# Query bias by a one-row product, late loads moved back, first statistics moved, in a two-layer gated cross-attention kernel

## The edit

The query bias was loaded as a column per partition (three loads of 32 partitions by 4 elements) and added by ScalarE and VectorE while they evicted the products. Now it is loaded as a row, three times into one partition, and a second product per group (one row of weights by a row of ones broadcast over 448 columns) adds it in PSUM. Of the loads, the value weights get a semaphore of their own, the head table goes from ScalarE's queue to SyncE's, and the value bias, output weights and feed-forward bias go behind the second batch's key copies. The first batch's statistics are taken ahead of the key splits, the second batch's are taken at the end of the first batch's round, directly ahead of the third's; GpSimd's powers follow. ScalarE runs one small activation before its first eviction.

```diff
-        b3q, at = carve(at, (G0,))
+        b3q, at = carve(at, (G0, 3, 32))
@@ VectorE: prepare_a
                     copy_queries(at.next(2))
+                    if at.first:
+                        stats_a(at.next())
+                        dve.wait_ge(w_in, 6 * SEG)
                     stats_a(at.next(2))
@@ VectorE: start
+            stats_a(batch_a_of(0))
             for j in range(NJ):
                 k_lo_a(batch_a_of(0), j, bank_of(3 + j))
             for g in range(G0):
                 dve.wait_ge(q_hi_done, g + 1)
-                tick(dve.scalar_tensor_tensor(out=qs[64:96, g].rearrange("p b q -> p (b q)"),
-                                              in0=q_bank[g][64:96, 0:448], scalar=b3q[64:96, g:g + 1],
-                                              in1=qs[64:96, g].rearrange("p b q -> p (b q)"),
-                                              op0=ALU.add, op1=ALU.subtract), "q_split")
+                low = qs[64:96, g].rearrange("p b q -> p (b q)")
+                tick(dve.tensor_tensor(low, q_bank[g][64:96, 0:448], low, ALU.subtract), "q_split")
...
             copy_queries(batch_a_of(0))
-            stats_a(batch_a_of(0))
-            dve.wait_ge(w_in, 7 * SEG)
-            stats_a(batch_a_of(1))
             maxima(batch_a_of(0), 0, 4)
@@ SyncE
+            for r in range(3):
+                sp.dma_start(b3q[0:1, :, r, :], b0q.rearrange("(a g d) -> a g d", a=1, g=G0)).then_inc(wq_in, SEG)
+            sp.dma_start(w0[:, 2, :], w0v).then_inc(wv0_in, SEG)
+            sp.dma_start(table[:], tables).then_inc(tab_in, SEG)
             load_ctx_a(batch_a_of(1))
-            for k, w in enumerate((w0v, w0o)):
-                sp.dma_start(w0[:, 2 + k, :], w).then_inc(w_in, SEG)
-            sp.dma_start(cols[:, 2:3], ...).then_inc(w_in, SEG)        # b0v
-            for t in range(NF):
-                sp.dma_start(cols[:, 3 + t:4 + t], ...).then_inc(w_in, SEG)   # f0b1
...
             stack_keys(batch_a_of(1))
+            (the loads of b0v, w0o and f0b1 that stood above)
@@ GpSimd
                     if what == "W":
+                        if b.first:
+                            power_c(b.next())
                         if left == 2:
                             power_c(b.next(2))
...
             power_c(batch_a_of(0))
-            power_c(batch_a_of(1))
@@ TensorE
                 if kind == "V" and b.first:
-                    pe.wait_ge(w_in, 7 * SEG)
+                    pe.wait_ge(wv0_in, SEG)
...
                         pe.matmul(q_bank[g][0:96, 0:448], w3q[:, g].rearrange("p r d -> p (r d)"), nrm_t[:],
-                                  start=True, stop=True).then_inc(pe_part, 1)
+                                  start=True, stop=False)
+                        pe.matmul(q_bank[g][0:96, 0:448].rearrange("p (a b) -> p a b", a=4),
+                                  b3q[0:1, g].rearrange("p r d -> p (r d)"),
+                                  ones[0:1, 0:112].unsqueeze(1).broadcast_to([1, 4, 112]),
+                                  start=False, stop=True).then_inc(pe_part, 1)
@@ ScalarE
-            act.dma_start(table[:], tables).then_inc(tab_in, SEG)
...
-            for r in range(3):
-                act.dma_start(b3q[32 * r:32 * r + 32], b0q.rearrange("(g p) -> p g", g=G0),
-                              allow_slow_non_contiguous=True).then_inc(wq_in, SEG)
+            act.wait_ge(const_set, 3)
+            act.activation(tg[:, 0:1], ones[:, 0:1], ACT.Copy)
...
-                    act.wait_ge(wq_in, 6 * SEG)
                     for g in range(G0):
                         act.wait_ge(pe_part, part[f"q{g}"])
                         act.activation(qs[0:96, g].rearrange("p b q -> p (b q)"), q_bank[g][0:96, 0:448],
-                                       ACT.Identity, bias=b3q[0:96, g:g + 1]).then_inc(q_hi_done, 1)
+                                       ACT.Copy).then_inc(q_hi_done, 1)
```

More of the change, by code:

```diff
@@ L280, in build @@
         ks_0 = [sem(f"ks_0{g}") for g in range(G0)]
-        wq_in, wk0_in = sem("wq_in"), sem("wk0_in")
+        wq_in, wk0_in, wv0_in = sem("wq_in"), sem("wk0_in"), sem("wv0_in")
         ctx_c = [sem(f"ctx_c{s}") for s in range(2)]
@@ L728, in _ @@
                   .then_inc(ctx_0[j], SEG)
+            for r in range(3):
+                sp.dma_start(b3q[0:1, :, r, :], b0q.rearrange("(a g d) -> a g d", a=1, g=G0)).then_inc(wq_in, SEG)
+            sp.dma_start(w0[:, 2, :], w0v).then_inc(wv0_in, SEG)
+            sp.dma_start(table[:], tables).then_inc(tab_in, SEG)
             load_ctx_a(batch_a_of(1))
-            for k, w in enumerate((w0v, w0o)):
-                sp.dma_start(w0[:, 2 + k, :], w).then_inc(w_in, SEG)
-            sp.dma_start(cols[:, 2:3], b0v.rearrange("(p a) -> p a", a=1)).then_inc(w_in, SEG)
-            for t in range(NF):
-                sp.dma_start(cols[:, 3 + t:4 + t], f0b1[t * D:(t + 1) * D].rearrange("(p a) -> p a", a=1))\
-                  .then_inc(w_in, SEG)
             sp.wait_ge(khi_done, NJ)
@@ L752, in _ @@
             stack_keys(batch_a_of(1))
+            sp.dma_start(cols[:, 2:3], b0v.rearrange("(p a) -> p a", a=1)).then_inc(w_in, SEG)
+            sp.dma_start(w0[:, 3, :], w0o).then_inc(w_in, SEG)
+            for t in range(NF):
+                sp.dma_start(cols[:, 3 + t:4 + t], f0b1[t * D:(t + 1) * D].rearrange("(p a) -> p a", a=1))\
+                  .then_inc(w_in, SEG)
             sp.dma_start(tmp[:], w1kv[:, 0:512]).then_inc(wk_in, SEG)
@@ L1176, in _ @@
             pe.wait_ge(atm_done, B)
+            pe.wait_ge(w_in, 6 * SEG)
             for t in range(T):
@@ L1412, in _ @@
             batch_a(batch_a_of(B - 1), left=0)
+            act.wait_ge(w_in, 6 * SEG)
             act.wait_ge(row_in, 13 * SEG)
```

## The program it belongs to

```python
q = split_heads(layernorm(x) @ Wq + bq)     # 16 heads of depth 8
k = split_heads(ctx @ Wk + bk)
v = split_heads(ctx @ Wv + bv)
attn = softmax(einsum('bhqd,bhkd->bhqk', q, k))
out = einsum('bhqk,bhkd->bhqd', attn, v)
x = x + tanh(g_xattn[0]) * (merge_heads(out) @ Wo + bo)
...
# second cross-attention: layernorm(ctx) is needed, its row statistics are taken in the first part
```

## Where the time went without the edit

| | |
|---|---|
| median of 3 runs | 690.67 us (685.3 to 699.25) |
| profiled execution, its own time | 686.99 us |
| its span in the trace | 685.2 us |
| TensorE busy | 588.3 us (86%) |
| VectorE busy | 508.7 us (74%) |
| ScalarE busy | 331.1 us (48%) |
| GpSimd busy | 343.2 us (50%) |
| mean granted TensorE clock | 0.945 of full speed |
| chain that ended last | PE 47%, DVE 20%, issue 9%, DMA 7%, POOL 6%, ACT 6% |

### One profiled run, no edit

The page is one execution under the profiler, slowest core; times in us unless marked ns, Lnnn a source line. Parts: engine busy times, 40 slices in busy tenths (PEclk is TensorE's granted clock), DMA queues, the critical chain, the costliest instruction groups (busy, mean ns, idle before and its releaser), DMA issues.

```text
span 685.2 us, 10068 instructions
## 1 busy us (share of the span) xinstructions
PE 588.3 (86%) x3793; PEld 376.6 (55%) x3793; DVE 508.7 (74%) x959; ACT 331.1 (48%) x574; POOL 343.2 (50%) x199
## 2 busy tenths in 40 slices
PE   4768999989999998873876999999999999999881
PEld 2326465555646554532443676666766667676661
DVE  2893889888888997976875677968788687966225
ACT  2414555556565556460333545647473755634400
POOL 4015655766566586513453627548283746656000
PEclk9967999999999999877879899999999999999995
DMA  4533413040322230011415235171533426142000
GB/s 123 127 88 75 131 47 86 29 114 20 95 50 65 68 92 1 24 74 40 109 39 136 62 74 136 45 180 46 135 91 94 104 51 158 45 113 69 0 1 13
DMA packets 22223, 52.22 MB, mean 76 GB/s; under 512 B 8150, under 2 KB 11926, under 8 KB 22112
## 3 DMA queue, kind: packets, MB, share of 16 engines
q1 hardware_dynamic: 18804, 46.72, 27.0%
q10 hardware_dynamic: 3372, 4.88, 2.9%
HBM read 16.55 MB, written 0.23 MB: 24 GB/s over the span
## 4 chain that ended last, share of the span: by engine, by line
PE 47%; DVE 20%; issue 9%; DMA 7%; POOL 6%; ACT 6%; SPq 4%; ACTq 1%; POOLq 0%; DVEq 0%
PE banks L1226 8%; PE banks L1061 6%; PE banks L1023 6%; DMA arena<-arena 6%; POOL arena L900 4%; PE banks L1252 4%; PE banks L1171 4%; PE banks L1045 4%; DVE arena L430 3%; PE banks L1004 3%; PE banks L1238 3%; PE banks L1007 3%; DVE arena L575 3%; SPq L783 2%; DVE arena L576 2%
## 5 line engine op out<-in xcount | busy, mean ns | idle before, releaser
L900 POOL TENSOR_TENSOR arena<-arena 128x1500 f32<-128x1500 f32 x32 | 109.5, 3422 | 147.2 <-DMA arena<-arena 147.2
L430 DVE TENSOR_REDUCE arena<-banks 112x1 f32<-112x500 f32 x192 | 123.9, 674 | 32.2 <-PE banks L1023 31.2
L855 POOL TENSOR_TENSOR arena<-arena 125x896 f32<-125x896 f32 x48 | 100.0, 2084 | 33.9 <-ACT arena L1370 32.5
L1252 PE MATMUL banks<-arena 125*128 125x224 f32 x416 | 99.0, 357 | 1.0 <-DVE arena L597 1.0
L1437 ACT ACTIVATE arena<-banks 125x448 f32<-125x448 f32 x96 | 52.2, 544 | 93.2 <-PE banks L1238 93.1
L1226 PE MATMUL banks<-arena 128*112 128x389 f32 x256 | 93.7, 509 | 2.4 <-ACT arena L1430 2.4
L1370 ACT ACTIVATE arena<-banks 125x896 f32<-125x896 f32 x96 | 87.7, 914 | 9.9 <-PE banks L1045 9.2
L580 DVE TENSOR_REDUCE arena<-banks 112x1 f32<-112x1556 f32 x32 | 56.8, 1776 | 46.9 <-PE banks L1226 46.9
L575 DVE TENSOR_TENSOR arena<-banks,arena 128x500 f32<-128x500 f32 x96 | 64.5, 672 | 24.5 <-POOL arena L900 13.6
L1252 PEld LDWEIGHTS banks<-arena 125*128 125x128 f32 x416 | 74.2, 192 | 9.6 <-issue 1.3
L1023 PE MATMUL banks<-arena 96*112 96x500 f16 x192 | 73.9, 416 | 5.9 <-DVE arena L430 5.3
(11 more groups left out here) (165 smaller groups left out, 854.4 us busy)
## 6 DMA issues: line engine op xcount, KB each, us to landing
arena<-arena SPq DMA_DIRECT2D x128, 187.5 KB, 3.4
arena<-arena SPq DMA_DIRECT2D x96, 93.8 KB, 2.2
ctx_nat<-in_ctx ACTq DMA_DIRECT2D x6, 672.0 KB
ctx_nat<-in_ctx SPq DMA_DIRECT2D x5, 750.0 KB
arena<-in_ctx SPq DMA_DIRECT2D x2, 750.0 KB
ctx_nat<-in_ctx SPq DMA_DIRECT2D x2, 672.0 KB
ctx_nat<-in_ctx SPq DMA_DIRECT2D x3, 250.0 KB
arena<-arena SPq DMA_DIRECT2D x2, 375.0 KB, 9.9
```

Of the source, the lines that this page charges most:

```text
L430: dve.tensor_reduce(max3[0:112, k // 3, k % 3:k % 3 + 1], bank[0:112, 0:NB], AX.X, ALU.max)\
L855: pool.tensor_tensor(psum[0:KP], pt[0][0:KP] if k == 1 else psum[0:KP], pt[c % RING_P][0:KP], ALU.add).then_inc(pooled, 1)
L900: pool.tensor_tensor(kr[b.s][:, a, 0:S], kr[b.s][:, a, 0:S], us[a % 2], ALU.add)\
L1252: mm = pe.matmul(acc[:, part], xn[b.s][0:KP, c, :] if c < NC else lat_s[b.s][0:KP, :], prob_t[0:KP, c, part], start=(c == 0), stop=(c == N ...
```

## On the chip

The kernel now needs 0.99% more time.

The kernel became slower by about 1%: 696.63 us against 691.52 us for the kernel before (medians), ratio 1.0099 with a 95% interval of 1.0073 to 1.0125. Single executions of either kernel scatter by some 10 to 15 us, and the ratio leaves out those more than 1.5% above the fastest of their kernel (five of the 20 before, one of the 20 after), so it stands for more than the 5.1 us between the medians.

What follows compares the result with a forecast made beforehand. Bound: TensorE's query products, then VectorE's score maxima before the first batch; TensorE from the second batch, VectorE close behind. Start -1 and wait +3 give +2 us, from about 688.5 to 690.5 us, range 685 to 697.

Steps and rivals of the forecast that it cites:

- The wait: End of the first batch's round: VectorE has no room for 3.3 us more, so TensorE waits about 3 us, never regained.
- the price of that wait, +3: Second batch's statistics directly ahead of the third's: TensorE's wait enters the sum as +3 us.
- a remote way to 704 us: The new wait lowers TensorE's clock for half a batch, some 15 us of work, ending near 704 us; slower 0.03.
- the base of the sum: Whole kernel: the terms were added to about 688.5 us; the profiled execution took 686.99 us.
- The start: -1: Start, up to VectorE's first reductions: of 2.8 us for the removed statistics 0.7 is left, perhaps 1; entered as -1 us.
- the wait for the bias: Start, TensorE's query products: their 0.97 us wait for the bias columns goes, entered as -1.0 us.
- the four bias products at 3.1 us: Start, TensorE: the bias product streams as many columns as the query products, so it costs about 3.1 us.
- if TensorE's clock kept up: Start: less idle time may keep TensorE's clock up (key block 1.11 us before the pause, 2.04 after), gaining perhaps 1 us.
- That one row contracts no faster than 128: Start, bias product on TensorE: contracting over one row only should not shorten it.
- The loads moved back cost nothing: Small loads moved back: waited for only near 89 us, so they cost nothing.

## Afterwards

### Why the prediction was wrong

**The main cause.** The change made the kernel slower because the second batch's statistics were taken directly ahead of the third's, where VectorE had no time left. TensorE waited 3.06 us for the first score reduction of the second round (the work on the second batch), then ran for some 4 us at a mixture of 2.4 and 1.2 GHz; that round grew from 30.17 to 34.99 us. With the statistics in VectorE's idle time after the first batch's reductions and all else as changed, the round took 30.56 us and the ratio to the kernel before was 1.0003 (0.9934 to 1.0071), against 1.0099 (1.0073 to 1.0125) with the change. The start, meant to pay for it, paid little: the bias product took 4.28 us more of TensorE, and the first reduction began at 32.19 instead of 31.97 us, where it began at 27.85 us with the bias product left out.

**The wait was forecast rightly.** The prediction said that there was no room at the end of the first batch's round and that TensorE would wait about 3 us that nothing gives back. The trace shows 3.06 us, and 3.05 us where the statistics were moved alone in the kernel before, with no other part of the change.

**First step that failed: the price of that wait, +3, measured +4.82.** The fall of TensorE's clock behind the wait was left out of the sum. It was named only as a remote way to 704 us, as if it fell either for half a batch or not at all; it fell for some 4 us. In one execution with ten idle products put into the wait, which leave the wait as it is, the granted clock stayed at 1.00 and the round took 33.44 us; so of the 4.82 us about 1.55 are the clock and the rest, 3.3 us, is the length of the added statistics (3.28 us).

**Second step that failed: the base of the sum.** From -1 for the start and +3 for the wait it should have been +2 us on the median of the kernel before. The prediction instead started from 688.5 us, between the profiled execution and the median, and so forecast 690.5 us, no slower than the 690.67 us it had been given, although its own terms said slower. The profiled execution of before ran below its kernel's median, and so did the one after (686.99 against 691.52 us, 691.18 against 696.63 us): a sum of terms belongs on the median.

**The start: -1, measured between -0.1 and -1.3 by the end of the first round, but not by its parts.** The prediction let the wait for the bias go, 1.0 us, and priced the four bias products at 3.1 us, so that VectorE's first reduction would come 0.7 us earlier, or 1 us if TensorE's clock kept up. The bias arrived earlier by 1.40 us, but the wait did not go: 0.75 us of it were left. The bias products cost more: the stage took 7.36 us with them and 3.08 without, 4.28 us. In the row of products every one, the query products too, now takes 0.92 us to the next, where the query products alone took 0.77 (3.08 by four). The weight loads show where that lies (last section); why was not tried. That one row contracts no faster than 128 was right: a pair of passes takes 0.99 us with either. So the first reduction came 0.22 us later, not earlier. But by the end of the first round the changed kernel was 1.27 us ahead (81.78 against 83.05 us), as its second key block took 1.10 us at the high clock and the same block before took 2.04. The prediction named this clock as a possibility, but the size was partly luck: in another execution with the same start, that with the ten idle products, the block took 1.88 us and the round ended only 0.10 us earlier (82.95 us).

**The terms together.** The start's -1.27 and the second round's +4.82 us are 3.55 us, or 4.72 with the other execution's -0.10; the medians differ by 5.1 us. The rest, about 0.4 to 1.6 us, is within the scatter of the executions and was not traced. The bias product and the late statistics cost about as much each (4.3 and 4.8 us), and only the first is paid for by what the start saved.

**The loads moved back cost nothing**, as forecast: no instruction of the changed kernel waits for them in its trace. With the statistics put back into the start and the bias product left out, but all loads as changed, the kernel took 685.55 us against 691.75, ratio 0.9929 (0.9884 to 0.9974).

**What stays open.** With the statistics put back into the start and the bias product kept, the round was mended (31.04 us) but the ratio was 1.0051 (1.0010 to 1.0092). Its one profiled execution had TensorE at 1.2 GHz from 23 to 33 us, which delayed the first reduction by 5.4 us; how often that happens, in it or in the changed kernel, can't be told from single profiles. With the statistics moved alone in the kernel before, the ratio was 1.0062 (1.0025 to 1.0099), though its profiled execution was only 0.7 us behind at the end of the second round; 3.9 us more came in the second attention, in a stretch whose length also varies in kernels without the move, and how much of the median's loss lies there is not known.

### What to carry to other kernels

Moving work from one idle place to a place whose idle time was not looked up is a trade of a known gain for an unknown wait: look for the idle row just in front of the new place. Where the row there showed none, as in this kernel, nearly the whole length of the work (3.28 us) arrived at the engine that waits next (3.06 us), with the clock's fall (1.55 us) on top, since that was TensorE. In the changed kernel's start VectorE showed idle time of 4.2 us before the reductions and of 3.5 us behind them, either as long as the 3.3 us of statistics. And taking a load out of one engine's queue pays only until the other engine that meets it becomes the later one: here one-row products dearer than the full ones had been took back 4.3 us.

### What the runs showed of the hardware

A product with one row of weights costs TensorE as much as one with 128: each takes 0.92 us to the next in the changed kernel's start. The weight loads there (PEld) say the same:

```profile
18.45 0.24 PEld L1116 LDWEIGHTS banks<-nrm_t,arena 128*96 128x96 f32 x2 [1.56 <-DMA arena<-in_L_xattn_bq]
19.38 0.24 PEld L1118 LDWEIGHTS banks<-ones,arena 1*96 1x96 f32 x2 [0.68 <-issue]
```

The two loads of a product together took 0.24 us with 128 rows and with one. The Trainium skill, "TensorE: Matmul & The Clock Gate", section "LDWEIGHTS (loading the stationary operand)", states that the time goes by columns and not by the rows contracted; the trace agrees.

The rows also show why eight products in turn took longer than eight times the pace before. In the changed kernel the first load of a product begins with the product itself (19.38 us for both), after 0.68 us without a load. In the kernel before, where query products followed each other, the loads began 0.37 us apart, each while the pass ahead of it ran:

```profile
20.31 0.16 PEld L1114 LDWEIGHTS banks<-nrm_t,arena 128*96 128x96 f32 x1 [0.21 <-issue]
20.69 0.16 PEld L1114 LDWEIGHTS banks<-nrm_t,arena 128*96 128x96 f32 x1 [0.21 <-issue]
```

What holds the load back (the change between 128 rows and one would be a guess) was not tried.

Part of the difference between executions lies in the second attention, where VectorE's subtraction of two SBUF operands is drawn out by GpSimd. Between the same two score reductions there, three of the eight profiled executions took 13.6 to 14.1 us and the other five 17.1 to 17.7 us. In the changed kernel with ten idle products in TensorE's wait, one of the long ones, VectorE and GpSimd:

```profile
472.57 3.59 POOL L897 TENSOR_TENSOR arena<-arena,rows 125x1536 f32<-125x1536 f32 x1
473.06 7.40 DVE L567 TENSOR_TENSOR arena<-arena 128x500 f16<-128x500 f32 x2 [0.19 <-ACT arena L1435]
476.13 3.78 POOL L903 TENSOR_TENSOR arena<-arena 128x1500 f32<-128x1500 f32 x1
```

In the kernel before, one of the short ones, with GpSimd idle for 3.06 us:

```profile
472.66 1.25 DVE L567 TENSOR_TENSOR arena<-arena 128x500 f16<-128x500 f32 x2
...
475.53 0.67 DVE L567 TENSOR_TENSOR arena<-arena 128x500 f16<-128x500 f32 x1
475.55 3.87 POOL L900 TENSOR_TENSOR arena<-arena 128x1500 f32<-128x1500 f32 x1 [3.06 <-DMA arena<-arena]
```

With GpSimd idle the pair of subtractions took 1.25 us; beside two long GpSimd instructions it took 7.40 us. A subtraction that began just ahead of GpSimd's instruction (475.53 us) was not drawn out. The Trainium skill, "GPSIMD Engine Reference", section "1. Specifications", states that GpSimd's SBUF interfaces are shared with VectorE and contended by VectorE instructions with two SBUF inputs; the trace agrees, with a stretch from 0.67 to about 3.7 us for one.
